# Rotary queries and keys of a sparse attention: projected row-wise and turned by TensorE, or projected already transposed, with the halves swapped by transfers

## What was changed

Queries and keys are projected with the weights as the stationary operand, so that they come out with the head dimension on the partitions. Each batch element has six pieces: two of keys (two groups side by side, 128 x 256) and four of queries (128 x 512). ScalarE copies a piece from PSUM to SBUF, four SBUF-to-SBUF transfers swap its blocks of 32 partitions, DVE multiplies the PSUM piece by cos, GpSimd multiplies the swapped one by sin and adds; ScalarE rounds the high part and DVE subtracts for the low part. Values are projected for all groups at once, twice per batch element, and kept in two buffers. `b_kx`, `b_qx` and their transposes are gone. The columns of Wq, Wog and the rows of Wo are reordered on the host to fit; SyncE's transfers become stages of the list; SELF_ORDER is rewritten, with stages `b_pr`, `b_ps`, `b_ph`, `b_v` in place of `b_pj`, `b_kx`, `b_qx`. The two `norm_guess` stages gain a wait for the previous use of the statistics.

```diff
+PIECES = (("k", 0), ("q", 0), ("q", 1), ("k", 1), ("q", 2), ("q", 3))
 # SyncE
+                elif kind == "b_pr":
+                    sp.wait_ge(raw_ready, n + 1)
+                    if n >= 2:
+                        sp.wait_ge(summed, n - 1)
+                    for to in range(0, P, D // 2):
+                        of = to + D // 2 if to % D == 0 else to - D // 2
+                        sp.dma_start(swap[to:to + D // 2, slot, 0:size], raw[what][of:of + D // 2, :]).then_inc(swapped[slot], 16)
 # GpSimd
-                elif kind == "b_pj":
-                    nc.gpsimd.tensor_tensor(rs[:, g % 2, t, ROT:ROT + D], t1[:, t, RG * D:ROT], t2[:, t, RG * D:ROT], ALU.add)
-                    nc.gpsimd.tensor_tensor(rs[:, g % 2, t, 0:ROT], t1[:, t, :], t2[:, t, :], ALU.add).then_inc(summed, 1)
+                elif kind == "b_ps":
+                    pool.wait_ge(swapped[slot], 16 * (P * 2 // D) * (n // 2 + 1))
+                    nc.gpsimd.tensor_tensor(here, here, sin.unsqueeze(1).broadcast_to([P, many, L]), ALU.mult)
+                    fb.wait_drained(pool, ("b_pr",) + s[1:])
+                    nc.gpsimd.tensor_tensor(t1[:, slot, 0:size], t1[:, slot, 0:size], swap[:, slot, 0:size], ALU.add)
 # ScalarE
-                elif kind == "b_kx":
-                    nc.scalar.activation(kt["h"][:, g % 2, :], fb.bank(s)[:, 0:L], ACT.Copy)
-                elif kind == "b_qx":
-                    nc.scalar.activation(qt["h"][:, g % 2, :, :], fb.bank(s)[:, :], ACT.Copy)
+                elif kind == "b_pr":
+                    nc.scalar.activation(raw[what][:, :], fb.bank(s)[:, 0:size], ACT.Copy).then_inc(raw_ready, 1)
+                elif kind == "b_ph":
+                    act.wait_ge(summed, n + 1)
+                    nc.scalar.activation(halves_of(s)["h"], t1[:, n % 2, 0:size], ACT.Copy).then_inc(rot_hi, 1)
 # DVE
-                elif kind == "b_kx":   # low part, 128 x 256
-                elif kind == "b_qx":   # low part, 128 x 512
-                elif kind == "b_pj":
-                    nc.vector.tensor_tensor(t1[:, t, :], ps[:, 0:ROT], cs[:, t, 0, :] (broadcast), ALU.mult)
-                    nc.vector.tensor_tensor(o5, r5[:, :, ::-1, :], cs[:, t, 1, :] (broadcast), ALU.mult).then_inc(turned, 1)
-                    fb.drained(nc.vector.scalar_tensor_tensor(va[:, t, g, :], vg[k % 2][:, t, g * D:(g + 1) * D], 1.0,
-                                                              ps[:, ROT:NPJ], ALU.add, ALU.mult), s)
+                elif kind == "b_ph":   # low part, 128 x 256 or 128 x 512
+                    nc.vector.tensor_tensor(to["l"], t1[:, n % 2, 0:size], to["h"].bitcast(F), ALU.subtract)
+                elif kind == "b_pr":
+                    nc.vector.tensor_tensor(t1[:, n % 2, 0:size], fb.bank(s)[:, 0:size], cos (broadcast), ALU.mult)
+                elif kind == "b_v":
+                    nc.vector.scalar_tensor_tensor(va[:, k % 2, t, :], vg[:, t, :], 1.0, fb.bank(s)[:, 0:G * D],
+                                                              ALU.add, ALU.mult)
 # TensorE
-                elif kind == "b_pj":
-                    project(fb.bank(s)[:, 0:NPJ], xnt columns t as weights, weight(O_PJ + g * CT * NPJ, NPJ, 0, NPJ), CT)
-                elif kind == "b_kx":   # 2 transposes
-                elif kind == "b_qx":   # 4 transposes
+                elif kind == "b_pr":
+                    for i in range(1 if what == "k" else 2):
+                        ins = project(fb.bank(s)[:, i * L:(i + 1) * L], weight(at, 2 * P, (n if what == "k" else i) * P, P),
+                                      lambda m, c: xnt[m][:, k % 2, c, :], CT)
+                elif kind == "b_v":
+                    project(fb.bank(s)[:, 0:G * D], xnt columns t as weights, weight(O_V, G * D, 0, G * D), CT)
                 elif kind == "b_s":
-                    fb.wait_drained(pe, ("b_kx", k, g))
-                    fb.wait_drained(pe, ("b_qx", k, g))
+                    pe.wait_ge(rot_ready, k * NPC + PIECES.index(("q", g)) + 1)
```

More of the change, by code:

```diff
@@ L32 @@
 NVG = G * D + HI
-NPJ = RG * D + 2 * D
-ROT = RG * D + D
 HT = H * D // P
+GP = G // 2
+PIECES = (("k", 0), ("q", 0), ("q", 1), ("k", 1), ("q", 2), ("q", 3))
+NPC = len(PIECES)
 O_IDX = 0
 O_VG = O_IDX + CT * NIDX
-O_PJ = O_VG + CT * NVG
-O_OG = O_PJ + CT * G * NPJ
+O_K = O_VG + CT * NVG
+O_Q = O_K + CT * GP * P
+O_V = O_Q + CT * 2 * P
+O_Q1 = O_V + CT * G * D
+O_OG = O_Q1 + 3 * CT * 2 * P
 O_WO = O_OG + CT * H * D
@@ L288, in logits, with piece, halves_of, last_scores @@
             return [("l", 0, s[2] * (HPT // HC) + half, s[3]) for half in range(HPT // HC)]
+        def piece(s):
+            what, n = PIECES[s[2]]
+            return what, n, s[1] * NPC + s[2], L if what == "k" else 2 * L
+        def halves_of(s):
+            what, n, _, size = piece(s)
+            if what == "k":
+                return {m: kt[m][:, n, :] for m in "hl"}
+            return {m: qt[m][:, n % 2, :, :].rearrange("p j l -> p (j l)") for m in "hl"}
+        def last_scores(s):
+            what, n, _, _ = piece(s)
+            k, unit = s[1], (n + 1) * 2 * T - 1 if what == "k" else (n - 2) * T + T - 1
+            if what == "k":
+                k -= 1
+            elif n < 2:
+                k, unit = k - 1, unit + G * T
+            return None if k < 0 else ("s", k, unit, 1)
         fb = Fills(psb[0:6], full[0:6], free[0:6],
-                   [n for s in stages if s[0] in ("a_vg", "b_og", "b_pj", "b_kx", "b_qx", "b_s", "b_t", "b_o", "b_w0", "b_w1a")
+                   [n for s in stages if s[0] in ("a_vg", "b_og", "b_pr", "b_v", "b_s", "b_t", "b_o", "b_w0", "b_w1a")
                     for n in (pair("s", s) if s[0] == "b_s" else [s])])
@@ L351, in _ @@
-            sp.wait_ge(both.ctt_ready, 1)
-            sp.dma_start(both.cin, ctxt[1].rearrange("(c p) l -> p c l", p=P)).then_inc(both.ctx_in, 16)
-            sp.wait_ge(both.neg_ready, 1)
-            sp.dma_start(both.mi, mask[1].rearrange("(t p) c -> p t c", p=P)).then_inc(both.mi_in, 16)
-            fb.wait_drained(sp, ("a_vg", batches - 1, T - 1))
-            sp.dma_start(both.gpt[0:LC, :], gp[0]).then_inc(both.gp_in, 16)
-            sp.wait_ge(both.next_split, N_NEXT)
-            sp.dma_start(both.dn_raw, w2[:, O_DN:N_W2]).then_inc(both.down_in, 16)
+            for s in stages:
+                kind, k, a = s[0], s[1], s[2:]
+                if kind == "w_in":
+                    n = 2 * k + a[0]
+                    sp.wait_ge(xn_ready, T * (n * batches // W2_PARTS + 1))
+                    here = slice(n * O_DN // W2_PARTS, (n + 1) * O_DN // W2_PARTS)
+                    sp.dma_start(w2_raw[:, here], w2[:, here]).then_inc(both.w2_in, 16)
+                elif kind == "b_pr":
+                    what, _, n, size = piece(s)
+                    slot = n % 2
+                    sp.wait_ge(raw_ready, n + 1)
[4 more added lines that the diff above has]
+                        sp.dma_start(swap[to:to + D // 2, slot, 0:size], raw[what][of:of + D // 2, :]).then_inc(swapped[slot], 16)
+                elif kind == "x_in":
+                    n, = a
+                    if n == 0:
+                        for j in range(HI // 2):
+                            fa.wait_drained(sp, ("si", batches - 1, T - 1, j))
+                        for made in mask_made:
+                            sp.wait_ge(made, batches)
+                        fb.wait_drained(sp, ("b_v", batches - 1, T - 1))
+                        sp.dma_start(both.cin, ctxt[0].rearrange("(c p) l -> p c l", p=P)).then_inc(both.ctx_in, 16)
+                        sp.dma_start(both.mi, mask[0].rearrange("(t p) c -> p t c", p=P)).then_inc(both.mi_in, 16)
+                        sp.dma_start(both.cst, k2).then_inc(both.const_in, 16)
+                    elif n == 1:
+                        sp.wait_ge(both.ctt_ready, 1)
+                        sp.dma_start(both.cin, ctxt[1].rearrange("(c p) l -> p c l", p=P)).then_inc(both.ctx_in, 16)
+                    elif n == 2:
+                        sp.wait_ge(both.neg_ready, 1)
+                        sp.dma_start(both.mi, mask[1].rearrange("(t p) c -> p t c", p=P)).then_inc(both.mi_in, 16)
+                    elif n == 3:
+                        fb.wait_drained(sp, ("a_vg", batches - 1, T - 1))
+                        sp.dma_start(both.gpt[0:LC, :], gp[0]).then_inc(both.gp_in, 16)
+                    else:
+                        sp.wait_ge(both.next_split, N_NEXT)
+                        sp.dma_start(both.dn_raw, w2[:, O_DN:N_W2]).then_inc(both.down_in, 16)
@@ L436, in _ @@
                     nc.gpsimd.tensor_scalar(wt1[:, :, :], wth[:, :, :], 1.0, None, ALU.add).then_inc(wt_ready, 1)
-                elif kind == "b_pj":
-                    g, t = a
-                    n = (k * G + g) * T + t
-                    pool.wait_ge(turned, n + 1)
-                    if n >= 2 * T:
-                        u = divmod(k * G + g - 2, G)
-                        fb.wait_full(pool, ("b_qx",) + u)
```

(71 more changed lines are left out.)

260 lines of the change are left out of this document (108 added, 152 removed).

## The program it belongs to

```python
# B = 32, L = 256, C = 256; H = 16 heads, G = 4 groups of keys and values, D = 64, K_SEL = 64
def self_attn(x):
    q = rope((x @ Wq).reshape(b, l, 16, 64)); k = rope((x @ Wk).reshape(b, l, 4, 64))
    # rope(z) = z * cos + concat(-z[32:], z[:32]) * sin, per head
    v = (x @ Wv).reshape(b, l, 4, 64) * sigmoid(x @ Wvg + bvg).reshape(b, l, 4, 64)
    I = index_scores(x)                       # [b, l, l] from Wqi, Wki, Wwi
    idx = top_k(I, 64)                        # 64 keys per query
    out = softmax(q . k[idx] * D**-0.5) @ v[idx]   # 4 heads share a group
    return (out.reshape(b, l, 1024) * sigmoid(x @ Wog + bog)) @ Wo
x = x + self_attn(layernorm(x))
x = x + cross_attn(layernorm(x), ctx, ...)    # 16 heads, 120 keys
x = x + moe(layernorm(x), ...)                # 8 experts, 2 per row
```

## Baseline

| what | before |
|---|---|
| time, median of 3 runs | 401.71 us (401.66 to 402.43) |
| profiled execution (slowest core) | span 398.4 us; the eight cores 396.7 to 398.8 us |
| busy time of PE, DVE, ACT, POOL | 366.0, 346.9, 266.3, 214.1 us |
| granted TensorE clock, mean | 0.983 to 0.987 |
| DMA | 13.87 MB; the stores of the output land 2.3 us after issue (median) |
| self phase | about the first 245 us of the span |

### One profiled run, no edit

How to read it: one execution, slowest core, us unless ns; L and a number is a source line. 1 busy time by engine, 2 the same in 40 slices (tenths; PEclk the granted TensorE clock), 3 DMA queues, 4 the chain that set the end, 5 groups by cost and what they waited for, 6 DMA issues and landing times. The chain is left out here.

```text
span 398.4 us, 9951 instructions; the slowest of 8 cores (396.7 to 398.8 us)
## 1 busy us (share of the span) xinstructions
PE 366.0 (92%) x3040; PEld 313.8 (79%) x3040; DVE 346.9 (87%) x1440; ACT 266.3 (67%) x872; POOL 214.1 (54%) x345
## 2 busy tenths in 40 slices
PE   1957989999999999999999998849999999999897
PEld 0947977888887888887889657737998998899796
DVE  4699999998889999999899985887999999898593
ACT  2654599755887777786699888765655866675141
POOL 0297468783476657468697783555073127206013
PEclk9978999999999999999999999997999999999999
DMA  7940200020001100000020003010011001000000
GB/s 183 316 156 0 81 2 2 2 79 2 2 2 24 58 2 0 2 2 2 2 56 14 26 2 107 26 27 1 15 26 35 7 13 29 27 2 2 27 2 26
DMA packets 9775, 13.87 MB, mean 35 GB/s; under 512 B 4252, under 2 KB 7164, under 8 KB 9596
## 3 DMA queue, kind: packets, MB, share of 16 engines
q1 hardware_dynamic: 9724, 13.25, 11.4%
HBM read 11.70 MB, written 1.05 MB: 32 GB/s over the span
## 5 line engine op out<-in xcount | busy, mean ns | idle before, releaser
L458 POOL TENSOR_TENSOR s_sm<-s_sm,s_rinv 128x512 f32<-128x512 f32 x64 | 66.4, 1061 | 29.3 <-DVE s_rinv L924 29.3
L621 ACT ACTIVATE s_sm<-s_sm,s_nm 128x256 f32<-128x256 f32 x128 | 63.6, 507 | 4.5 <-DVE s_nm L915 4.5
L915 DVE CUSTOM_DVE_ANT_0 s_sm<-s_ps,s_mb 128x256 f32<-128x256 f32 x128 | 47.6, 418 | 4.0 <-issue 2.9
L635 ACT ACTIVATE s_pt<-s_ps 128x512 f32<-128x512 f32 x64 | 36.3, 600 | 13.5 <-PE s_ps L1135 12.2
L1553 ACT ACTIVATE w_raw<-w_raw,nmx 128x120 f32<-128x120 f32 x112 | 42.5, 383 | 0.3 <-PEq L215 0.3
L1931 PE MATMUL x_ps<-x_x2th,wh 128*128 128x256 f32 (+1 forms) x136 | 40.4, 297 | 1.7 <-DVE x_x2tl L1661 1.5
L1931 PE MATMUL x_ps<-x_x2tl,wh 128*128 128x256 f32 (+1 forms) x136 | 38.5, 283 | 0.0
L1931 PE MATMUL x_ps<-x_x2th,wl 128*128 128x256 f32 (+1 forms) x136 | 38.5, 283 | 0.0
L1135 PE MATMUL s_ps<-idn,s_sm 128*128 128x128 f32 x256 | 37.1, 278 | 0.9 <-POOL s_sm L458 0.9
L1495 POOL TENSOR_TENSOR x_hrl<-x_hf,x_hrh 128x256 fp32r<-128x256 f32 x32 | 23.0, 738 | 27.6 <-ACT x_hrh L1609 27.4
L956 PE MATMUL s_ps<-s_pt,s_va 128*64 128x256 f32 x256 | 34.5, 391 | 0.4 <-ACT s_pt L635 0.4
(11 more groups left out here) (239 smaller groups left out, 1271.0 us busy)
## 6 DMA issues: line engine op xcount, KB each, us to landing
w_raw<-in_w SPq DMA_DIRECT2D x8, 385.0 KB, 4.1
s_sm<-in_w SPq DMA_DIRECT2D x2, 512.0 KB, 7.5
s_pt<-in_w SPq DMA_DIRECT2D x2, 512.0 KB, 7.0
w_raw<-in_w SPq DMA_DIRECT2D x1, 1024.0 KB, 5.0
s_pt<-in_w SPq DMA_DIRECT2D x2, 384.0 KB, 7.5
s_g1t<-in_w SPq DMA_DIRECT2D x2, 384.0 KB, 9.5
x<-in_x SPq DMA_DIRECT2D x1, 768.0 KB, 10.6
out_dram<-x_ob SPq DMA_DIRECT2D x3, 256.0 KB, 2.3
```

Of the source, the lines that this page charges most:

```text
L458: nc.gpsimd.tensor_tensor(two, two, rinv[:, u % DEEP, 2 * j:2 * j + 2].unsqueeze(2) .broadcast_to([P, 2, L]), ALU.mult).then_inc(pr_ready[ ...
L621: ins = nc.scalar.activation(sm[:, u % DEEP, h, :], sm[:, u % DEEP, h, :], ACT.Exp, bias=nm[:, u % DEEP, h:h + 1], scale=-1.0, accum_out=r ...
L635: fb.drained(nc.scalar.activation(pt[:, u % 2, :, j * 2 * P:(j + 1) * 2 * P], fb.bank(s)[:, :].rearrange("p (k n) -> p k n", k=T), ACT.Cop ...
L915: ins = nc.vector.tensor_tensor_reduce(out=sm[:, u % DEEP, h, :], in0=fb.bank(s)[:, i * L:(i + 1) * L], in1=mb[:, t, :], scale=-SCALE, sca ...
```

## Measured

New time over old: 1.0145, so slower.

The changed kernel takes 408.22 us (median of 4 runs, 406.63 to 409.0) where the kernel before takes 401.88 us on the same chips (401.66 to 402.43): ratio 1.0145, 95% interval 1.0119 to 1.0171. It is slower, and outside the predicted range.

What follows compares the result with a forecast made beforehand. TensorE was taken to bound the self phase, with VectorE close behind. Of 11 us off TensorE about 10 were kept, the rest lost to waits: 401.7 - 10.2 = 391.5 us, between 386 and 397.5.

Steps and rivals of the forecast that it cites:

- TensorE loses 11 us: Self phase: each of sixteen groups loses six transposes, 11.8 us, less 1 us for more projection matmuls; about 11 us less.
- VectorE loses 22 us and so doesn't become the bound: Self phase: fewer products by cos and sin, low parts and value products; about 22 us less, more than TensorE loses.
- GpSimd rises from 38 to 45 us and has the room: Rotation of queries and keys: two passes over each piece, some 45 us where about 38 stood; GpSimd has room.
- ScalarE gains about 10 us: Self phase: ScalarE's work grows by about 10 us, for which it has the room.
- The swap chain might come late, about 403 us: First scores of each group or batch element: TensorE waits about 0.8 us in 16 groups, near 403; slower given 0.08.

## Afterwards

### Why the prediction was wrong

The main cause of the loss is that the low parts of queries and keys now read two SBUF operands on VectorE, while GpSimd, which reads SBUF too, is busy 23.8 us longer than before. The two engines hold each other up for whole instructions. With the 24 low parts alone made from one SBUF operand the kernel took 401.5 us instead of 408.2 (6.7 us), its low parts 673 and 407 ns instead of 936 and 847, and the changed kernel's loss was gone. The Trainium skill, in "SBUF — State Buffer", section "Who interferes with whom", states this rule: a VectorE instruction with two SBUF inputs contends with a GpSimd instruction that reads SBUF, one with at most one SBUF input outside the fast modes doesn't. The trace agrees (936 ns with two, 673 with one; the product by cos, from PSUM, undisturbed at 678). A smaller part is the new written order: with one normalization, which waits for GpSimd, moved 35 stages later, the kernel took 405.2 us (3.0 us less).

Step by step:

- **TensorE loses 11 us: right.** Its busy time went from 366.0 to 354.9 us. It didn't come off the time, since TensorE now waits for others: from 50 to 100 us it was busy 42.73 us where it had been 48.72.
- **VectorE loses 22 us and so doesn't become the bound: the step that failed.** It went from 346.9 to 347.8 us and was busy 49.37 of the 50 us from 50 to 100. The priced fall was 22 us: 16.7 for the products by cos and sin, 3 for the low parts, 3 for the products of the values. The table gives what the groups take of VectorE's queue, each instruction counted from its start to the next one's start (or to its own end, where the engine then idles). The last column is the changed kernel with its low parts made from one SBUF operand, 401.5 us:

| VectorE's groups, us | before | priced change | after | low parts from one operand |
|---|---|---|---|---|
| products by cos and sin | 25.4 | -16.7 | 12.3 | 12.3 |
| low parts | 15.0 | -3 | 20.2 | 12.3 |
| products of the values with their gate | 4.6 | -3 | 2.6 | 2.6 |
| normalization of x (`xn`), all 16 | 7.5 | 0 | 11.5 | 11.5 |
| its operations on 2 columns (variance, integer steps) | 2.6 | 0 | 8.1 | 6.8 |
| mask of the selected keys | 1.9 | 0 | 3.6 | 2.7 |
| low parts of weights, 1232 columns | 7.8 | 0 | 8.7 | 8.7 |

  Three things went wrong in the sum. First, the low parts were priced by a row whose first operand lies in PSUM, while the diff moves it to SBUF: 5.2 us more where 3 less were priced. Second, the last four rows, which the change doesn't touch, grew by 12.1 us in all, beside a busier GpSimd: a single-operand operation of 128x2 went from 183 to 580 ns. With the multiplications by sin left out, `xn` fell from 933 to 724 ns. Third, the products were priced by their listed durations, which overlap. In the timeline of the kernel before (core 3) they start 0.39 and 0.40 us apart and are listed with 0.47 and 0.48:

```profile
103.48 0.47 DVE L885 TENSOR_TENSOR front_f<-s_ps,s_cs 128x320 f32<-128x320 f32 x1
103.87 0.48 DVE L888 TENSOR_TENSOR s_t<-s_ps,s_cs 128x320 f32<-128x320 f32 x1
104.27 0.21 DVE L898 SCALAR_TENSOR_TENSOR s_va<-s_vg,s_ps 128x64 f32<-128x64 f32 x1
104.40 0.48 DVE L838 TENSOR_SCALAR front_f<-s_ps,s_wt 128x256 f32<-128x256 f32 x1
```

  So the 64 products of before hold the queue for 25.4 and not 30.7 us, and 13.1 us went where 16.7 were priced; of the values' 3 us, 2.0 went.
- **GpSimd rises from 38 to 45 us and has the room: mis-sized, and the wrong question.** Its rotation rose to 54.6 us. The terms as written (32 passes of 1.06 us, 16 of half that) add up to 42.4, not 45. The passes of 512 columns took 1293 and 1350 ns, not 1060: the 1060 was from a product whose second operand is one number repeated for many columns. The page of before had a row of the right form, an addition of two full operands in the next phase. And whether GpSimd has room is not all: its busy time is time in which VectorE's two-operand work stands. With the 24 multiplications by sin left out the kernel took 400.4 us, 7.8 us less, and VectorE, with the same work, 7.4 us less.
- **ScalarE gains about 10 us: near enough**, 7.3 us.
- **The swap chain might come late, about 403 us: not what happened.** GpSimd waited 6.6 us in all for transfers, off the path; with the transfers gone and a ring of three buffers in their place the kernel took 406.3 us for 408.2, and its average core 404.1 us for 404.3, so they are worth 2 us at most. That a late chain would be dear is true: in an order that doesn't hide it the kernel took 448.3 us. The slower time came by another way than the one I named. The Trainium skill, in "SBUF — State Buffer", section "Who interferes with whom", says that DMA never contends with a compute engine; the run in which all transfers leave and the low parts stay at 966 ns agrees.

Two rows of the groups view before, of groups that the change doesn't touch, told of the contention. They are one operation in one form, in the self phase with GpSimd busy and in the next phase:

```profile
L737 DVE TENSOR_SCALAR xn<-x,mv,rstd 128x256 f32<-128x256 f32 x12 | 6.7, 599 | 0.0
...
L1654 DVE TENSOR_SCALAR xn<-x,mv,rstd 128x256 f32<-128x256 f32 x4 | 1.5, 408 | 0.5 <-POOL rstd L1439 0.5
```

And this is GpSimd's row of that page with two full operands, which was to be used instead of 1060:

```profile
L1487 POOL TENSOR_TENSOR x_xb<-x,front_f 128x512 f32<-128x512 f32 x4 | 5.1, 1287 | 0.0
```

What stays open is the other 10 us, between 401.5 and the predicted 391.5. The eight additions of the attention's output to x, two per batch element, show where they go. With the low parts from one operand the fourth starts 7.2 us ahead of the kernel before (160.4 for 167.6 us, mean of the cores), the eighth only 1.9 us ahead (246.1 for 248.0). So most of the gain is there after two batch elements and is given back in the last two, where no engine is full: from 200 to 250 us TensorE is busy 42.3 us at a granted clock of 0.93, for 46.9 at 1.00 before, and VectorE 37.9. One part of that is shown in the changed kernel: with the one normalization moved 35 stages later, the last batch element takes 32.7 us from its predecessor's last addition to its own, as before, instead of 35.0, and the kernel 405.2 us. It wasn't run together with low parts from one operand, so whether the two add up isn't known. The rest is only argued: VectorE is at 338.5 us where the sum had 325, and the table above gives 10 us for the four stretched groups and 5 us for gains that were priced too high. More GpSimd work alone, 14.1 us of it, cost the kernel before 3.8 us. So the contention on the low parts is shown as the cause of the loss; why there is no gain without it is shown in part only.

### What to carry to other kernels

Price an operation by a row with the same places of its operands (PSUM or SBUF) and the same number of full operands, not only of the same shape, and what it costs a full queue by the distance between starts, on VectorE as on TensorE (0.39 us for a listed 0.47 here). If a change moves VectorE's input from PSUM to SBUF while GpSimd is busy, or adds GpSimd work beside VectorE's work on SBUF, add up to one GpSimd instruction (1.1 to 1.35 us here) for each VectorE operation that meets one, and look at minimum, median and maximum of a group: a floor with a long tail is a neighbour, not a slower form. "The engine has room" is an argument for its own queue only. And look what stands behind a stage that waits for another engine: one such stage, moved 35 places, was worth 3 us here.

### What the runs showed of the hardware that was not expected

- Very short operations suffer most in proportion: `TENSOR_SCALAR` on 128x2 took 582 and 580 ns on average for 177 and 183, with maxima of 1824 and 1034 ns for 259 and 282, which is what waiting out GpSimd's instructions would give. Single-operand work is thus not safe as such: `xn` (256 columns, one tile from SBUF and two numbers per partition) went from 599 to 933 ns, while the top-8 search, also on one SBUF tile, stayed at 416 ns, and low parts made by the form that also writes its accumulator took 673 ns, no more than from PSUM (683). The Trainium skill, in "SBUF — State Buffer", section "Who interferes with whom", lists scaling operations without the accumulator among those that can take both ports and contend. That they contend agrees with these rows; that `xn` takes both ports isn't shown, as its fastest, 401 ns, is no faster than an operation of 256 columns from PSUM (413).
- A small change near the start can move TensorE's clock, and with it all that follows. This is the window from 40 to 50 us (core 6: stretch, then busy us of PE, PEld, DVE, ACT, POOL, the granted clock, DMA share, GB/s) of the kernel before:

```profile
40.00:50.00 10.00, 9.41 (x78) 8.91 (x76) 9.84 (x40) 5.66 (x19) 4.13 (x8) 1.00 0.28 80
```

  The same window of the kernel before with only the first operand of its low parts taken from SBUF, 406.7 us in all:

```profile
40.00:50.00 10.00, 8.99 (x48) 8.48 (x47) 8.86 (x29) 3.45 (x9) 3.78 (x7) 0.66 0.34 80
```

  And of the kernel before with 14 us more of GpSimd additions, 405.4 us in all:

```profile
40.00:50.00 10.00, 9.17 (x55) 9.18 (x56) 8.20 (x30) 4.72 (x15) 4.84 (x8) 0.74 0.28 80
```

  In the ten microseconds ahead the granted clock was 0.93, 0.83 and 0.84. PE is busy about 9 us in all three, but at a granted clock between its two levels of 1.2 and 2.4 GHz it gets 48 and 55 matmuls done where 78 were done at 2.4. Not all cores do this, so what the clock costs can be read inside one execution. In the last two kernels two cores (0.95 and 1.00) and three cores (1.00) keep the clock in this window; they reach the first addition 1.9 and 1.0 us before the others. All cores together are 4.2 and 2.5 us behind the kernel before there, so the clock in this window is less than half of the delay; the rest wasn't traced. An experiment on the kernel before that moves anything in the first 50 us measures this too; compare at a later point of the span as well.
- The same in the changed kernel after a gap in the last batch element (windows view, core 6). PE is busy 2.26 of 5 us, and in the next 5 us the granted clock is 0.52, nearly the lower level of 1.2 GHz:

```profile
225.00:230.00 5.00, 2.26 (x22) 1.87 (x22) 3.80 (x7) 2.65 (x7) 4.50 (x10) 1.00 0.00 0
230.00:235.00 5.00, 4.36 (x24) 3.76 (x26) 4.61 (x34) 4.47 (x20) 3.28 (x5) 0.52 0.00 0
```

  With low parts from one operand the stretch from 200 to 250 us shows the same mean, 0.93, so this isn't what parts those two kernels. With the one normalization 35 stages later PE is busy 4.36 us from 225 to 230, the clock stays at 1.00 in the next 5 us, and the kernel takes 405.2 us for 408.2.
